# Two heads' keys in one contraction in the last layer of a fused cross-attention kernel

## The chip, the cores and the metric

The kernel runs on the 8 cores of one Trainium2 chip, all with the same program. Each core takes 16 of the 128 batches (64 tokens of 128 features each), so nothing passes between cores. The metric is the device time of the slowest core in microseconds.

## The reference

Two layers run one behind the other; all arithmetic is float32. The first has three blocks. Self-attention and cross-attention have 16 heads of 64. Then comes a gated feed-forward block. The second, called the last layer here, is a cross-attention with 8 heads of 128 and a final norm.

```
x = attention(norm(x), norm(x)) + x           # 16 heads of 64, keys from x
x = attention(norm(x), context) + x           # 16 heads of 64, keys from the context (64 x 96 per batch)
h, gate = split(norm(x) @ w_geglu.T + b)      # 512 each
x = (h * gelu(gate)) @ w_ffout.T + b + x
# last layer, 8 heads of 128
score = (x @ Wq)(context @ Wk).T / sqrt(128), masked;  w = softmax(score)
out = concat_heads(w @ (context @ Wv)) @ Wo + x
return (out - mean) * rsqrt(var + eps) * gamma + beta
```

## The kernel before

A core's 1024 rows are four groups (g = 0 to 3) of 4 batches, 256 tokens, 2 tiles of 128 rows. Twelve attention steps v run one behind the other: 0 to 3 self-attention of the four groups, 4 to 7 cross-attention, 8 to 11 the last layer; the feed-forward block of group f runs beside step f + 6. A step has two units, u = 2v and 2v + 1, of two batches each, and four stages s = 0 to 3. The order in which each engine takes its work is written out by hand: every engine loops over v and s and calls the same helpers. Two lists, `first_half(v, s)` and `second_half(v, s)`, say which results pass through the ring, four PSUM banks that TensorE fills in turn (`ring_filled`, `ring_empty`, `ring_release`). A bank can be filled again when the copy out of it four uses earlier is done.

In a unit of the last layer TensorE computes scores (`scores`) into `ps_s`. VectorE takes the maximum and subtracts it (`shift`), ScalarE takes the exponential (`exps`), VectorE sums and takes reciprocals (`sums`), and GpSimd multiplies (`weigh`). TensorE transposes the weights through the ring (`turn`). They are copied to `pt`. TensorE computes the values through the ring (`values`; the projections of value and output are folded into one weight, `fold_vo`). They are copied to `vt`, and `heads_out` multiplies weights and values. Because the output projection is folded in, the sum over heads is the output row itself.

Before the change the scores of a unit lie so that a head's parity c is the upper or lower half of the partitions. The transposed weights then have the keys of one batch (e) in each half. `heads_out` contracts 64 keys of one head at a time. It leaves four partial sums, two parities by two batches, in `ps_o` (for the last unit, 23, in `ps_s`). `last_residual` adds the two parities and the rows of x, in four VectorE instructions for a group. For the last two groups (`joined`) x comes in by an identity product on TensorE, ScalarE copies the odd heads out (`odd_heads`), and VectorE adds the even ones. The last group is done by tiles: `TAIL_NORMS`, with `norm_stats`, `root` on GpSimd, `centre`, `scale_out`, and a DMA for each tile.

All copies of values to `vt` are ScalarE's (`on_act`), and so are all copies of weights to `pt` in the last layer. The feed-forward rows (`ffn_head`) are transposed by TensorE, scaled in PSUM by VectorE (`scale_rows`), copied as a high half by ScalarE (`high`) and as a low half by VectorE (`low`), and the gate products need both. In the steps of the last layer VectorE scales them ahead of the sums of that stage and takes the low half right behind the sums (`soon`); in the other steps both come behind the sums and the copies of that stage.

A float32 product is two instructions on TensorE; a product of high and low halves is three of one pass.

Of the kernel before, what the change touches and what calls it, by code (L numbers as in the profile page):

```python
# [14 lines left out]
P = 128  # L15
# [5 lines left out]
TPG = TOK // P  # L21
# [67 lines left out]
def pv_total(u):  # L89
    return 4 * (u + 1)  # L90
# [4 lines left out]


def joined(v):

    return LAST_STEP - 1 <= v <= LAST_STEP
# [140 lines left out]
def on_act(use):  # L240
# [6 lines left out]
    if use[0] == "turn":  # L247
        return not narrow(use[1]) or use[2] == 0
    return use[0] == "value"
# [19 lines left out]
def build(nc, t, out):  # L269
    with ExitStack() as stack:  # L270
# [105 lines left out]
        half_added, odd_copied, resid_done = sem("half_added"), sem("odd_copied"), sem("resid_done")  # L376
# [24 lines left out]
        def last_bank(u):  # L401

            return ps_s if u == UNITS - 1 else ps_o

        def odd_total(g, tiles):

            return 2 * (g + 1 - (NG - 1) + tiles[0])
# [25 lines left out]
        def fold_parts(use):  # L433
# [7 lines left out]
            mm = [(ps[:, k, :], wv_last[:, 4 * c + k, :], wo_last[:, 4 * c + k, :]) for k in range(4)]  # L441
# [70 lines left out]
        def _(pe):  # L512
# [77 lines left out]
            def scores(u):  # L590
# [23 lines left out]
                for m in range(4):  # L614
                    for e in range(2):
                        for c in range(2):
                            b, h, at = 2 * p + e, 2 * m + c, p * HALF + (2 * m + e) * SEQ
                            mm = pe.matmul(ps_s[64 * c:64 * c + 64, at:at + SEQ], yt[0:a.kw + 1, par, b, h * SEQ:(h + 1) * SEQ],  # L618
                                           kt[0:a.kw + 1, tokens(v, b, 1)], start=True, stop=True)
                            if (m, e) == (3, 1):  # L620
                                mm.then_inc(scores_done, 1)
# [27 lines left out]
            def heads_out(u):  # L649
# [17 lines left out]
                if p == 0:  # L667
                    wait(pe, resid_done, group(v))
                if u == UNITS - 1:
                    pe.wait_ge(shifted, UNITS)  # L670
                if joined(v):
                    for e in range(2):
                        part = slice(64 * e, 64 * e + 64)
                        pe.matmul(last_bank(u)[0:64, e * HALF + p * D:e * HALF + (p + 1) * D], ident[part, part],
                                  x[part, group(v) * TPG + p, :], start=True, stop=False)
                for m in range(4):
                    for e in range(2):
                        for c in range(2):
                            part, h, at = slice(64 * e, 64 * e + 64), 2 * m + c, (2 * m + c) * SEQ
                            mm = pe.matmul(last_bank(u)[64 * c:64 * c + 64, e * HALF + p * D:e * HALF + (p + 1) * D],  # L680
                                           pt[part, u % 2, at:at + SEQ], vt[part, u % 2, h * D:(h + 1) * D],
                                           start=(m == 0 and (c == 1 or not joined(v))), stop=(m == 3))
                            if m == 3:
                                mm.then_inc(pv_done, 1)
# [116 lines left out]
        def values_out(eng, copy, use):  # L801
# [4 lines left out]
            copy(vt[:, u % 2, h * HALF:(h + 1) * HALF], ring_bank(use)[:, :]).then_inc(ring_release(use), 1)  # L806

        @block.scalar
        def _(act):
# [48 lines left out]
            def odd_heads(v, tiles):  # L858

                g, n, at = group(v), len(tiles), tiles[0] * D  # L860
                act.wait_ge(pv_done, pv_total(2 * v + tiles[-1]))
                for e in range(2):
                    copy(flat(orow[64 * e:64 * e + 64, g, tiles[0]:tiles[0] + n, :]),
# [432 lines left out]
```

## Time and profile before

| | |
|---|---|
| median of three runs | 250.56 us (250.47 to 250.88) |
| the profiled execution's own time | 250.75 us |
| its span on the slowest core | 249.0 us (cores: 248.1 to 249.0) |
| TensorE busy, share of the span | 96% |
| VectorE, ScalarE, GpSimd | 70%, 63%, 35% |
| mean granted TensorE clock, by core | 0.873 to 0.880 |
| mean DMA rate | 37 GB/s |

The span runs from the first to the last instruction of the slowest core, and the rest of the execution's time lies around it. The share of busy time is a mean over stages with different limits. The granted clock is a share of full speed, 2.4 GHz. A step's number is not in the trace; it follows from the order of the lines.

### The profile page before, as it was taken

Reading aid. Unit: us, or ns where it says so; the run is one execution under the profiler, and the core shown is the slowest. Engines: PE = TensorE matmul, PEld = TensorE weight load, DVE = VectorE, ACT = ScalarE, POOL = GpSimd, SP = SyncE. Lnnn points to the kernel's source line nnn. Section 1 sums busy time; section 2 is a strip of 40 time slices with the busy share of each in tenths; the row PEclk is TensorE's granted clock in tenths of the full one; section 3 lists DMA queues with packets and bytes.
Section 4 is the critical chain, followed back from the end, with each engine's and each line's share of the span. In section 5 each row is a group of like instructions: output and inputs, shape, how many; then the busy total and the mean of one; then the engine's idle time right before and its main releaser. Section 6 shows DMA issues by size and latency. Waiting matters only on the chain.

```text
span 249.0 us, 8784 instructions; the slowest of 8 cores (248.1 to 249.0 us)
## 1 busy us (share of the span) xinstructions
PE 239.6 (96%) x3820; PEld 222.0 (89%) x3820; DVE 175.3 (70%) x366; ACT 156.1 (63%) x273; POOL 87.2 (35%) x94
## 2 busy tenths in 40 slices
PE   7899999999999999999999999998999999999991
PEld 7888999999998999999999999997999998998881
DVE  2877597477668837856794982669489476878985
ACT  3667976787577666757656784836916915824381
POOL 2048727628423540642133240225132411231342
PEclk9988888888888888888888888888999999999999
DMA  7599051043023000000000000000000000000002
GB/s 125 96 278 244 13 140 33 4 127 89 3 66 109 3 3 0 3 3 4 1 3 3 3 3 3 0 3 3 3 3 4 0 3 0 4 3 21 3 3 65
DMA packets 5768, 9.16 MB, mean 37 GB/s; under 512 B 1473, under 2 KB 3521, under 8 KB 5730
## 3 DMA queue, kind: packets, MB, share of 16 engines
q1 hardware_dynamic: 5730, 8.60, 13.5%
q8 instruction: 30, 0.49, 0.8%
q14 instruction: 8, 0.07, 0.1%
HBM read 8.07 MB, written 0.52 MB: 35 GB/s over the span
## 4 chain that ended last, share of the span: by engine, by line
PE 88%; DVE 8%; issue 1%; ACT 1%; POOL 1%; POOLq 0%; DVEq 0%; ACTq 0%
PE ps_ring L254 15%; PE ps_ring L255 14%; PE ps_ring L256 14%; PE ps_ring L697 10%; PE ps_o L660 7%; PE ps_ring L629 7%; PE ps_s L603 7%; PE ps_ring L563 3%; PE ps_s L618 3%; PE ps_o L515 2%; PE ps_ring L539 2%; PE ps_o L680 2%; PE ps_ring L532 1%; DVE prob L1098 1%; DVE smax L1091 1%
## 5 line engine op out<-in xcount | busy, mean ns | idle before, releaser
L1223 POOL TENSOR_TENSOR prob<-prob,ssum 128x1024 f32<-128x1024 f32 (+1 forms) x24 | 38.9, 1620 | 86.9 <-DVE ssum L1105 86.9
L811 ACT ACTIVATE qk<-ps_ring 128x512 f32<-128x512 f32 (+1 forms) x66 | 39.2, 595 | 20.9 <-PE ps_ring L256 20.8
L811 ACT ACTIVATE vt<-ps_ring 128x512 f32<-128x512 f32 x48 | 27.9, 597 | 6.0 <-PE ps_ring L256 5.7
L1091 DVE TENSOR_REDUCE smax<-ps_s 128x16 f32<-128x1024 f32 (+1 forms) x24 | 25.0, 1041 | 8.9 <-PE ps_s L603 7.1
L1103 DVE TENSOR_REDUCE ssum<-prob 128x16 f32<-128x1024 f32 (+1 forms) x24 | 24.7, 1031 | 4.8 <-ACT prob L841 4.7
L841 ACT ACTIVATE prob<-prob 128x1024 f32<-128x1024 f32 (+1 forms) x24 | 21.9, 914 | 9.6 <-DVE prob L1098 9.5
L1098 DVE TENSOR_TENSOR prob<-ps_s,smax 128x1024 f32<-128x1024 f32 (+1 forms) x24 | 25.1, 1044 | 0.7
L629 PE MATMUL ps_ring<-ident,prob 128*128 128x128 f32 x160 | 24.0, 296 | 0.0
L1001 DVE TENSOR_TENSOR ot_lo<-ps_o,ot_hi 128x512 fp32r<-128x512 f32 x32 | 20.4, 680 | 4.4 <-ACT ot_hi L811 4.3
L660 PEld LDWEIGHTS ps_o<-pt,vt 64*64 64x64 f32 x1024 | 18.4, 149 | 4.7 <-issue 3.6
L811 ACT ACTIVATE ot_hi<-ps_o 128x512 fp32r<-128x512 f32 x32 | 17.3, 593 | 8.1 <-PE ps_o L660 7.7
L254 PE MATMUL ps_ring<-xt_hi,w_self_lo 128*128 128x256 f32 x64 | 20.3, 317 | 0.8 <-DVE xt_lo L945 0.7
L660 PE MATMUL ps_o<-pt,vt 64*64 64x64 f32 x1024 | 20.7, 238 | 0.4 <-DVE ot_lo L1001 0.3
L629 PEld LDWEIGHTS ps_ring<-ident,prob 128*128 128x128 f32 x160 | 20.2, 151 | 0.7 <-POOL prob L1223 0.2
L603 PE MATMUL ps_s<-qk 64*64 64x64 f32 x1024 | 20.3, 238 | 0.3 <-ACT qk L811 0.3
L603 PEld LDWEIGHTS ps_s<-qk 64*64 64x64 f32 x1024 | 18.8, 152 | 1.0 <-ACT qk L811 0.5
L1208 POOL TENSOR_TENSOR varp<-moments,eps 128x2 f32<-128x2 f32 x12 | 2.9, 238 | 47.8 <-DVE moments L964 47.8
L256 PE MATMUL ps_ring<-xt_hi,w_self_hi 128*128 128x256 f32 x64 | 19.1, 298 | 0.0
L255 PE MATMUL ps_ring<-xt_lo,w_self_hi 128*128 128x256 f32 x64 | 19.1, 298 | 0.0
L930 DVE TENSOR_SCALAR ps_ring<-ps_ring,raw_a 128x256 f32<-128x256 f32 x12 | 6.5, 543 | 16.3 <-PE ps_ring L532 16.3
L922 DVE COPY pt<-ps_ring 128x512 f32<-128x512 f32 x16 | 10.9, 682 | 9.7 <-PE ps_ring L629 9.5
L811 ACT ACTIVATE pt<-ps_ring 128x512 f32<-128x512 f32 x24 | 14.3, 597 | 5.0 <-PE ps_ring L629 4.0
(147 smaller groups left out, 673.3 us busy)
## 6 DMA issues: line engine op xcount, KB each, us to landing
wo_raw<-in_wo SPq DMA_DIRECT2D x2, 512.0 KB, 6.3
raw_a<-in_wqk SPq DMA_DIRECT2D x3, 256.0 KB, 6.5
raw_a<-in_wv SPq DMA_DIRECT2D x1, 512.0 KB, 6.4
raw_b<-in_wq SPq DMA_DIRECT2D x1, 512.0 KB, 7.0
raw_a<-in_wq SPq DMA_DIRECT2D x1, 512.0 KB, 3.3
raw_b<-in_w_geglu SPq DMA_DIRECT2D x1, 512.0 KB, 3.4
raw_b<-in_wo SPq DMA_DIRECT2D x1, 512.0 KB, 6.9
kt<-in_ctx SPq DMA_DIRECT2D x1, 384.0 KB, 5.8
```

The costliest lines, as they stand in the source:

```text
L254: pe.matmul(out, w_lo, v_hi, start=True, stop=False)
L255: pe.matmul(out, w_hi, v_lo, start=False, stop=False)
L256: return pe.matmul(out, w_hi, v_hi, start=False, stop=True)
L603: mm = pe.matmul(ps_s[64 * c:64 * c + 64, r * HALF + (2 * m + e) * SEQ:r * HALF + (2 * m + e + 1) * SEQ], qk[part, par, 2 * m + c, at:at + ...
L629: last = pe.transpose(ring_bank(use)[:, m * P:(m + 1) * P], prob[:, u % 2, at:at + P], ident[:, :])
L660: mm = pe.matmul(ps_o[64 * r:64 * r + 64, e * HALF + j * SEQ:e * HALF + (j + 1) * SEQ], vt[part, u % 2, h * 64:(h + 1) * 64], pt[part, u % ...
L697: last = pe.matmul(ps, wo[w][:, j, :], ot[o][:, j, :], start=(count == 0), stop=(count == 23))
L811: return act.activation(dst, src, ACT.Copy)
L1091: dve.tensor_reduce(top, ps, AX_X, ALU.max).then_inc(max_done, 1)
L1098: dve.tensor_tensor(p, ps, top.unsqueeze(2).to_broadcast([P, a.heads, SEQ]), ALU.subtract).then_inc(shifted, 1)
L1103: dve.tensor_reduce(total, p, AX_X, ALU.add).then_inc(sum_done, 1)
L1223: pool.tensor_tensor(p, p, ssum[:, u % 2, 0:a.heads].unsqueeze(2).to_broadcast([P, a.heads, SEQ]), ALU.mult).then_inc(prob_ready, 1)
```

## The change

The last layer's scores put the batch e, not the head's parity, on the halves of the partitions, so that the transposed weights hold the keys of heads 2m and 2m + 1 in 128 partitions. `heads_out` contracts both at once, 8 products for a unit instead of 16, and the sum over all heads is complete in PSUM, one half of `ps_o` for a group (`last_rows`; the last tile in `ps_s`). The values have to lie likewise. `fold_vo` is ordered by parity, and each half of a unit's values is copied in two pieces of 64 partitions, which move the parity h to its half. From group 2 on, VectorE makes the copies of the second half (units 20 to 22); ScalarE keeps the rest. The residual of groups 0 to 2 is one VectorE instruction. The last group takes x by an identity product over 128 rows, and its norm reads PSUM. The copy of unit 23's weights to `pt` goes from ScalarE to VectorE. In step 7, too, VectorE scales the feed-forward rows ahead of the sums. The diff, without what was only removed along with these:

```diff
 def pv_total(u):
-    return 4 * (u + 1)
+    return 4 * min(u + 1, NARROW_UNITS) + 2 * max(u + 1 - NARROW_UNITS, 0)
...
-        return not narrow(use[1]) or use[2] == 0
-    return use[0] == "value"
+        return use[2] == 0 if narrow(use[1]) else use[1] < UNITS - 1
+    return use[0] == "value" and (use[1] < 2 * (LAST.first + 2) or use[2] == 0 or use[1] == UNITS - 1)
...
+        def last_rows(g, tiles):
+            if (g, tiles[0]) == (NG - 1, TPG - 1):
+                return ps_s[:, 0:D]
+            at = g % 2 * HALF + tiles[0] * D
+            return ps_o[:, at:at + len(tiles) * D]
...
-            mm = [(ps[:, k, :], wv_last[:, 4 * c + k, :], wo_last[:, 4 * c + k, :]) for k in range(4)]
+            mm = [(ps[:, k, :], wv_last[:, 2 * k + c, :], wo_last[:, 2 * k + c, :]) for k in range(4)]
...
-                for m in range(4):
+                for h in range(a.heads):
                     for e in range(2):
-                        for c in range(2):
-                            b, h, at = 2 * p + e, 2 * m + c, p * HALF + (2 * m + e) * SEQ
-                            mm = pe.matmul(ps_s[64 * c:64 * c + 64, at:at + SEQ], yt[0:a.kw + 1, par, b, h * SEQ:(h + 1) * SEQ],
+                        b, at = 2 * p + e, p * HALF + h * SEQ
+                        mm = pe.matmul(ps_s[64 * e:64 * e + 64, at:at + SEQ], yt[0:a.kw + 1, par, b, h * SEQ:(h + 1) * SEQ],
...
                 if p == 0:
-                    wait(pe, resid_done, group(v))
+                    wait(pe, resid_done, group(v) - 1)
...
-                if joined(v):
-                    for e in range(2):
-                        part = slice(64 * e, 64 * e + 64)
-                        pe.matmul(last_bank(u)[0:64, e * HALF + p * D:e * HALF + (p + 1) * D], ident[part, part],
-                                  x[part, group(v) * TPG + p, :], start=True, stop=False)
+                rows = last_rows(group(v), [p])
+                if v == LAST_STEP:
+                    pe.matmul(rows, ident[:, :], x[:, group(v) * TPG + p, :], start=True, stop=False)
                 for m in range(4):
                     for e in range(2):
-                        for c in range(2):
-                            part, h, at = slice(64 * e, 64 * e + 64), 2 * m + c, (2 * m + c) * SEQ
-                            mm = pe.matmul(last_bank(u)[64 * c:64 * c + 64, e * HALF + p * D:e * HALF + (p + 1) * D],
-                                           pt[part, u % 2, at:at + SEQ], vt[part, u % 2, h * D:(h + 1) * D],
+                        at = m * P + e * SEQ
+                        mm = pe.matmul(rows[64 * e:64 * e + 64, :], pt[:, u % 2, at:at + SEQ],
+                                       vt[:, u % 2, e * HALF + m * D:e * HALF + (m + 1) * D],
+                                       start=(m == 0 and v < LAST_STEP), stop=(m == 3))
...
+            for e in range(2):
+                ins = copy(vt[64 * h:64 * h + 64, u % 2, e * HALF:(e + 1) * HALF], ring_bank(use)[64 * e:64 * e + 64, :])
+            ins.then_inc(ring_release(use), 1)
...
-                    if (v, s) == (LAST_STEP, 1):
-                        odd_heads(v - 1, range(TPG))
-                    if (v, s) == (LAST_STEP + 1, 2):
-                        for m in TAIL_NORMS:
-                            odd_heads(v - 1, norm_tiles(m))
...
+                if m in TAIL_NORMS:
+                    rows = {k: last_rows(NG - 1, [k]) for k in norm_tiles(m)}
+                    dve.wait_ge(pv_done, pv_total(2 * LAST_STEP + norm_tiles(m)[0]))
...
+                    src = last_rows(NG - 1, [k]) if m in TAIL_NORMS else rows[:, k, :]
...
+            def last_residual(v):
+                g = group(v)
+                dve.wait_ge(pv_done, pv_total(2 * v + 1))
                 ring_read(dve, [("down", g)])
+                dve.tensor_tensor(flat(orow[:, g, :, :]), last_rows(g, range(TPG)), flat(rows_of(g)), ALU.add).then_inc(resid_done, 1)
...
-                        soon = [("ffn_head", f)] if s == 1 and f is not None and attn(v) is LAST else []
+                        soon = [("ffn_head", f)] if s == 1 and f is not None and late(v) else []
...
+                            elif use[0] == "value" and not on_act(use):
+                                values_out(dve, copy, use)
```

## Rows read from the trace of the kernel before

**Rows 1.** The head of the page, with part 1: busy us of each engine.

```profile
span 249.0 us, 8784 instructions; the slowest of 8 cores (248.1 to 249.0 us)
...
PE 239.6 (96%) x3820; PEld 222.0 (89%) x3820; DVE 175.3 (70%) x366; ACT 156.1 (63%) x273; POOL 87.2 (35%) x94
```

**Rows 2.** Waits of TensorE: us in total, times, longest.

```profile
PE ps_ring L254 <- DVE fxt_lo L945: 0.8, 1, 0.8
```

**Rows 3.** Windows: us, busy by engine, then granted clock, DMA share, GB/s.

```profile
14.00:15.00 1.00, 0.74 (x16) 0.47 (x19) 0.95 (x2) 0.60 (x1) 0.00 (x0) 0.81 0.84 202
...
17.00:169.00 152.00, 152.00 (x2520) 142.04 (x2518) 105.40 (x191) 104.30 (x180) 60.21 (x55) 0.81 0.14 39
169.00:172.60 3.60, 2.46 (x130) 2.29 (x129) 3.05 (x7) 1.40 (x4) 1.87 (x2) 0.81 0.02 5
...
175.00:200.00 25.00, 24.97 (x353) 23.52 (x352) 16.29 (x35) 17.26 (x31) 6.55 (x7) 1.00 0.01 2
200.00:232.00 32.00, 32.00 (x432) 28.77 (x430) 25.11 (x62) 15.30 (x29) 6.71 (x9) 1.00 0.02 6
```

**Rows 4.** Timeline of step 7, TensorE then VectorE: start, us, instruction, idle before.

```profile
168.56 0.49 PE L532 MATMUL ps_ring<-ident,xrow 128*128 128x128 f32 x2
...
170.47 1.29 PE L603 MATMUL ps_s<-qk 64*64 64x64 f32 x64
172.57 0.42 PE L254 MATMUL ps_ring<-fxt_hi,w_self_lo 128*128 128x256 f32 x1 [0.81 <-DVE fxt_lo L945]
...
169.15 1.21 DVE L1103 TENSOR_REDUCE ssum<-prob 128x16 f32<-128x1024 f32 x1
...
171.11 0.53 DVE L930 TENSOR_SCALAR ps_ring<-ps_ring,raw_a 128x256 f32<-128x256 f32 x1
172.09 0.42 DVE L945 TENSOR_TENSOR fxt_lo<-ps_ring,fxt_hi 128x256 fp32r<-128x256 f32 x1 [0.45 <-ACT fxt_hi L811]
```

**Rows 5.** Timeline of the end, by engine: ScalarE, VectorE, TensorE.

```profile
241.43 0.62 ACT L811 ACTIVATE pt<-ps_ring 128x512 f32<-128x512 f32 x1
...
241.25 0.58 DVE L993 SCALAR_TENSOR_TENSOR orow<-orow,rstd,vecs 128x128 f32<-128x128 f32 x2
241.75 0.61 DVE L984 SCALAR_TENSOR_TENSOR orow<-orow,moments,vecs 128x128 f32<-128x128 f32 x2
...
244.81 0.29 DVE L960 BATCH_NORM_STATS2 stats<-orow 128x6 f32<-128x128 f32 x1
...
242.54 1.09 PE L680 MATMUL ps_s<-vt,pt 64*64 64x128 f32 x30
```

**Rows 6.** Timeline of TensorE in step 8.

```profile
202.40 1.10 PE L680 MATMUL ps_o<-vt,pt 64*64 64x128 f32 x32
203.43 2.05 PE L563 MATMUL ps_ring<-wf_t,hidden 128*128 128x128 f32 x16
205.41 1.15 PE L618 MATMUL ps_s<-kt,qk 97*64 97x64 f32 x32
```

**Rows 7.** Timeline of step 9: ScalarE, VectorE, TensorE.

```profile
208.98 1.07 ACT L811 ACTIVATE vt<-ps_ring 128x512 f32<-128x512 f32 x2
...
211.02 0.38 ACT L811 ACTIVATE fxt_hi<-ps_ring 128x256 fp32r<-128x256 f32 x1 [0.50 <-DVE ps_ring L930]
...
211.72 0.37 DVE L945 TENSOR_TENSOR fxt_lo<-ps_ring,fxt_hi 128x256 fp32r<-128x256 f32 x1
...
212.44 0.39 PE L254 MATMUL ps_ring<-fxt_hi,w_self_lo 128*128 128x256 f32 x1
```

**Rows 8.** Timeline of VectorE in step 10.

```profile
226.68 0.64 DVE L922 COPY qk<-ps_ring 96x512 f32<-96x512 f32 x1
227.24 1.10 DVE L993 SCALAR_TENSOR_TENSOR orow<-orow,rstd,vecs 128x128 f32<-128x128 f32 x2
228.65 0.69 DVE L1091 TENSOR_REDUCE smax<-ps_s 128x8 f32<-128x512 f32 x1 [0.31 <-PE ps_s L618]
...
229.99 0.86 DVE L1030 TENSOR_TENSOR orow<-ps_o,x_rows 64x256 f32<-64x256 f32 x2
```

More of the change, by code:

```diff
@@ L805, in values_out @@
                 eng.wait_ge(pv_done, pv_total(u - 2))
-            copy(vt[:, u % 2, h * HALF:(h + 1) * HALF], ring_bank(use)[:, :]).then_inc(ring_release(use), 1)
+            if narrow(u):
+                copy(vt[:, u % 2, h * HALF:(h + 1) * HALF], ring_bank(use)[:, :]).then_inc(ring_release(use), 1)
+                return
+            for e in range(2):
+                ins = copy(vt[64 * h:64 * h + 64, u % 2, e * HALF:(e + 1) * HALF], ring_bank(use)[64 * e:64 * e + 64, :])
+            ins.then_inc(ring_release(use), 1)
         @block.scalar
@@ L856, in projection_out @@
                 copy(projt[:, :], ring_bank(use)[:, 0:TOK]).then_inc(ring_release(use), 1)
[L858 to L863, printed above, removed]
-                         last_bank(2 * v + tiles[-1] if n < TPG else 2 * v)[64:128, e * HALF + at:e * HALF + at + n * D]).then_inc(odd_copied, 1)
             split_self(0)
@@ L880, in _ @@
                             turn_out(act, copy, use)
-                        elif use[0] == "value":
+                        elif use[0] == "value" and on_act(use):
                             values_out(act, copy, use)
@@ L959, in norm_stats @@
                 for k in norm_tiles(m):
-                    dve.bn_stats(stats[:, k, :], rows[:, k, :]).then_inc(stat, 1)
+                    dve.bn_stats(stats[:, k, :], rows[k] if m in TAIL_NORMS else rows[:, k, :]).then_inc(stat, 1)
                 dve.wait_ge(stat, stats_total(m))
@@ L983, in centre @@
                 for k in norm_tiles(m):
-                    ins = dve.scalar_tensor_tensor(out=rows[:, k, :], in0=rows[:, k, :], scalar=moments[:, stat_set(m), k, 0:1], in1=vecs[:, 0, :],
+                    src = last_rows(NG - 1, [k]) if m in TAIL_NORMS else rows[:, k, :]
+                    ins = dve.scalar_tensor_tensor(out=rows[:, k, :], in0=src, scalar=moments[:, stat_set(m), k, 0:1], in1=vecs[:, 0, :],
                                                    op0=ALU.subtract, op1=ALU.mult)
@@ L1009, in residual @@
                 dve.tensor_tensor(xs, ring_bank(use)[:, 0:TOK], xs, ALU.add).then_inc(ring_release(use), 1)
-            def last_residual(v, tiles):
-                g, n = group(v), len(tiles)
-                dve.wait_ge(pv_done, pv_total(2 * v + tiles[-1]))
+            def last_residual(v):
+                g = group(v)
+                dve.wait_ge(pv_done, pv_total(2 * v + 1))
                 ring_read(dve, [("down", g)])
-                at = tiles[0] * D
-                bank = last_bank(2 * v + tiles[-1] if n < TPG else 2 * v)
-                if joined(v):
-                    for e in range(2):
-                        dst = flat(orow[64 * e:64 * e + 64, g, tiles[0]:tiles[0] + n, :])
-                        dve.wait_ge(odd_copied, odd_total(g, tiles) + e + 1)
-                        ins = dve.tensor_tensor(dst, bank[0:64, e * HALF + at:e * HALF + at + n * D], dst, ALU.add)
-                    ins.then_inc(resid_done, 1)
-                    return
-                for c in range(2):
-                    for e in range(2):
-                        rows = slice(64 * e, 64 * e + 64)
-                        dst = flat(orow[rows, g, tiles[0]:tiles[0] + n, :])
-                        ins = dve.tensor_tensor(dst, bank[64 * c:64 * c + 64, e * HALF + at:e * HALF + at + n * D],
-                                                dst if c else flat(x[rows, g * TPG + tiles[0]:g * TPG + tiles[0] + n, :]), ALU.add)
-                        if c == 0:
-                            ins.then_inc(half_added, 1)
-                    if c == 0:
-                        dve.wait_ge(half_added, 2 * (g + 1))
-                ins.then_inc(resid_done, 1)
+                dve.tensor_tensor(flat(orow[:, g, :, :]), last_rows(g, range(TPG)), flat(rows_of(g)), ALU.add).then_inc(resid_done, 1)
             def products(use):
@@ L1151, in _ @@
                         if (v, s) == (LAST_STEP, 1):
-                            last_residual(v - 1, range(TPG))
+                            last_residual(v - 1)
                         for use in second_half(v, s):
@@ L1157, in _ @@
                                 turn_out(dve, copy, use)
+                            elif use[0] == "value" and not on_act(use):
+                                values_out(dve, copy, use)
                             elif use[0] in ("head", "ffn_head") and use not in soon:
```

24 lines of the change are left out of this document (8 added, 16 removed).

## The prediction

> **What bounds the kernel now.** The reading starts with the head of the page: TensorE is busy 239.6 of 249.0 us [rows 1]. So an edit is worth something where it shortens TensorE's work, takes away one of its waits, or shortens a stretch in which it is not the bound. The list of its waits shows one of size behind the start, 0.8 us for `fxt_lo`, the low half of a feed-forward block's rows [rows 2]. The windows place it: from 17 to 169 us TensorE is busy 152.00 of 152.00 us, and from 169 to 172.6 only 2.46 of 3.60 [rows 3]. The reader should see the clock column of the same rows too. It is 0.81 (between the two levels, 1.2 and 2.4 GHz) through the long stretch, and 1.00 (the 2.4 GHz level) from 175 us on, with TensorE as busy as before. The timelines give the causes. In step 7 the scores of unit 15 end at 170.47 + 1.29 = 171.76, and the gate products wait until 172.57 for a VectorE queue that runs sums, scaling and low half one behind the other [rows 4]. In the last two steps no feed-forward work is left to fill TensorE, and the end hangs on a relay: weights, transposes, copies to `pt`, the last value product (ended 242.54 + 1.09 = 243.63), copies of odd heads, residual, norm [rows 5].
>
> **The change, part by part.**
>
> *Feed-forward rows sooner (step 7).* VectorE is free for `scale_rows` where it now starts the sums, at 169.15; that span begins under the tail of the instruction before, so I take 169.25. The transposes that it waits for were issued ahead of the value product and are done by then. Scaling 0.53 (to 169.8), ScalarE's high half beside the sums, sums 1.21, reciprocal about 0.2 (to 171.2), low half 0.42: `fxt_lo` at about 171.65 against 172.51 now [rows 4]. TensorE's scores end at 171.76, so the 0.81 goes; if scaling is 0.2 late, 0.1 of it stays. What is queued behind: the sums of unit 14 end 0.55 later, and GpSimd's weighting and TensorE's transposes of that unit behind them, but TensorE takes those only after twelve gate products, six value products and a projection of 24. One query copy comes about 1 later; its bank is wanted after the gate products. I cost both at nothing; without that cover they would cost 0.55 and 1. The gain is less than 0.81, because the clock rises just behind the stall: if it rises at the same moment whatever TensorE does, the 0.8 us are filled at 0.81, which is 0.65. I take -0.65 (bounds -0.8 and -0.5).
>
> *Two heads' keys at once.* A unit's value product is now 32 instructions of 64x64 on 128 columns, four in the array at once. The timeline has them from 202.40 to 203.43, where the next line begins: 32 ns each [rows 6]. The new one is 16 instructions, 128 rows by 64 columns, on the same 128 columns. No row shows that shape; two bound it. A 128x128 one on 128 columns takes (205.41 - 203.43) / 16 = 124 ns, so without overlap 1.98 us a unit; the scores, 97 rows by 64 columns in alternating halves, take 1.15 / 32 = 36 ns on 64 columns, so 72 ns on 128 and 1.15 us a unit [rows 6]. Both old forms scale with columns over tiles in flight, so the nearest is the scores' form: 16 x 62 to 72 = 1.0 to 1.15 against 1.03. I take no change; low bound 0.5 a unit (16 at 32 ns), high 1.98. The scores themselves keep number and shape.
>
> The Trainium skill speaks against this edit: "TensorE: Matmul & The Clock Gate", part 3 on packing, says a weight load overlaps running matmuls only where the row group differs, which it never does in the new form. The scores' 36 ns disagree, since they use all row groups as well and run twice as fast as one tile alone. By the rule a unit would be near the 1.98 us above, by the row 1.1.
>
> *Double value copies.* Each half of a late unit's values is now two 64-partition copies, and a copy's time goes with columns. On ScalarE two cost 1.07, so steps 8 and 9 gain about 2 x 1.0 us each. In step 9 ScalarE's queue then reaches `fxt_hi` about 0.45 later (0.50 of idle time is there), which moves `fxt_lo` from 211.72 by at most 0.4; TensorE starts the gates at 212.44, 0.35 after `fxt_lo` ends now [rows 7]. Cover for all but 0.05. I take 0; were the cover gone, 0.45 a step.
>
> *Step 10 on VectorE.* Removed: the residual of group 1 as four instructions at 0.43, now one: -1.3. Added: two copies each of units 20 and 21 at 0.56 to 0.64: +2.2 to +2.6. Between them lie 0.31 of idle time ahead of the maximum, and output scaling that took 1.10 beside GpSimd's weighting and 0.58 elsewhere, so up to 0.5 comes back by starting later [rows 5, 8]. Left: 0.1 to 0.5, in front of the last query copy, which TensorE's last scores wait for. I take +0.15.
>
> *The end.* VectorE's list in step 11 loses the wait for ScalarE's odd heads and one residual add, gains two copies, and then the copy of unit 23's weights, which stood on ScalarE at 241.43 and now stands behind the centring at 241.75 [rows 5]. With +0.7 for that: it starts at about 242.4 and ends at 243.1. The last value product therefore starts at 243.1 instead of 242.4; with its identity product (two 128x128 instructions, 0.25) and 1.03 to 1.15 it ends at about 244.5, against 243.63. Behind it ScalarE's copies and the two adds are gone: statistics begin 0.07 after it, 244.55 against 244.81 [rows 5]. From there the chain is the same. So -0.26 (bounds -0.9, if the copy finds room earlier, and +0.5, if GpSimd's weighting slows the queue).
>
> Groups 0 to 2 write other PSUM halves now, so a value product no longer waits for the residual before; the trace shows no TensorE wait there, so nothing is gained.
>
> Sum: -0.65 + 0 + 0 + 0.15 - 0.26 = -0.76. The profiled execution took 250.75 for its span of 249.0, 0.19 over the median; so 249.99 on its own scale and 250.56 - 0.76 = 249.8 for the median.
>
> **The rivals.** *Eaten up (no gain).* If VectorE's copies cost 0.64 and more and output scaling stays at 1.10, step 10 loses 0.6 to 0.8 in place of 0.15, and the end, which hangs on the same queue, another 0.3: 250.4 to 250.8, up to 251.4. For it: the copy's longer figure, and that TensorE already waits for that query copy. Against: the idle time and the shorter residuals.
>
> *The clock stays low (slower).* The rise to 1.00 comes within a microsecond of the only gaps of TensorE in 152 us [rows 3, 4]. If the gap is what lifts it, filling the largest gap keeps 0.81 to the end. TensorE's 25 and 32 us of windows from 175 to 232 would be 1/0.81 as long, +13.4, less the gains of 0.8 and 0.3: about 263. For it: that coincidence. Against: from 14 to 15 us TensorE stood still for 0.26 us at 0.81 and nothing rose, and behind 175 us it is as busy as before without falling back [rows 3]; and a gap of 0.3 ahead of the scores stays. It decides if `PEclk` is still 0.81 at 180 us. The same page of the Trainium skill, part 1, says that a peak-current limit holds a die at 13/16 while dense matmuls on its cores last; by that rule this rival would come true, and the trace agrees on the 0.81 but not on what follows 175 us.
>
> *The product doesn't overlap (slower).* At 1.98 us a unit, 0.95 more for units 16 to 19, 22 and 23 and some 0.5 for unit 20: +6, so about 255. Against it speak the scores' 36 ns.
>
> *The product is twice as fast.* At 32 ns an instruction it saves 0.5 for units 16 to 19 and 23: about 248. The scaling with columns speaks against it.
>
> **How the numbers follow.** The forecast, 0.52: 249.8, its own range 249.2 to 250.4. Eaten up, 0.22. Clock, 0.16. No overlap, 0.04. Twice as fast, 0.06. Leaving out the clock and the product without overlap, 0.20 together, the range is 248.0 to 251.4. About 0.2% (0.5 us) is what a measurement of this kernel tells from no change. Faster than 250.06: 0.41 of the forecast's chance and 0.06 = 0.47. Within: 0.11 of the forecast's and 0.14 of eaten up = 0.25. Slower than 251.06: 0.08 + 0.16 + 0.04 = 0.28.
>
> **What would show it.** TensorE's wait for `fxt_lo` gone from the list and step 7's gates right behind the scores; `PEclk` 1.00 from about 173 us; a late value product of 16 instructions in 1.0 to 1.15 us; ScalarE about 2 us busier in each of steps 8 and 9, and TensorE without a new wait there; the last query copy of step 10 no more than 0.5 later against TensorE's work before it; the last value product held by VectorE's copy to `pt`, and statistics following it at once. The prediction is wrong if the clock rises late, if the product takes 2 us, or if a ring bank that ScalarE now frees 1 us later holds TensorE in steps 8 and 9.

## The result, and the profile of the changed kernel

The changed kernel takes 251.56 us (median of 8) where the kernel before, run beside it, takes 250.66: a ratio of 1.0036, with a 95% interval of 1.0022 to 1.005. It is slower by about 0.9 us; 249.8 had been forecast, and 251.4 was the upper end of the range. The profiled execution took 251.36 us.

The head of the changed kernel's page, the lines that answer to [rows 1]:

```profile
span 249.6 us, 8501 instructions; the slowest of 8 cores (249.0 to 249.6 us)
...
PE 240.9 (97%) x3680; PEld 222.6 (89%) x3680; DVE 175.6 (70%) x362; ACT 160.6 (64%) x276; POOL 87.0 (35%) x94
```

TensorE's waits behind 100 us (us in total, times, longest), against [rows 2]:

```profile
PE ps_s L614 <- DVE qk L911: 1.2, 1, 1.2
PE ps_s L671 <- DVE pt L911: 0.5, 1, 0.5
...
PE ps_ring L250 <- DVE fxt_lo L934: 0.2, 1, 0.2
```

Windows, columns as in [rows 3]:

```profile
169.00:172.60 3.60, 3.49 (x136) 3.44 (x137) 3.57 (x7) 2.64 (x5) 1.69 (x1) 0.81 0.02 5
...
175.00:200.00 25.00, 24.95 (x355) 23.44 (x353) 16.17 (x35) 17.97 (x31) 6.73 (x7) 1.00 0.01 2
200.00:232.00 32.00, 31.78 (x360) 28.39 (x362) 23.93 (x57) 18.65 (x33) 6.65 (x9) 1.00 0.02 6
232.00:249.60 17.60, 11.68 (x156) 8.98 (x153) 14.09 (x45) 5.96 (x11) 6.49 (x11) 1.00 0.08 24
```

In step 7 TensorE is now busy 3.49 of 3.60 us, against 2.46 [rows 3], and its wait of 0.8 us for `fxt_lo` is gone. The wait of 0.2 that bears the same name lies in step 9. The clock is 1.00 behind 175 us. So the first edit did what it should. What is new are waits on VectorE: 1.2 us for the last query copy, and 0.5 for unit 23's weights.

The clock column is a share of 2.4 GHz, as in [rows 3]. The timeline of the changed kernel's step 7, VectorE and TensorE, against [rows 4]:

```profile
168.89 0.54 DVE L919 TENSOR_SCALAR ps_ring<-ps_ring,raw_a 128x256 f32<-128x256 f32 x1
169.34 1.21 DVE L1077 TENSOR_REDUCE ssum<-prob 128x16 f32<-128x1024 f32 x1
170.75 0.36 DVE L934 TENSOR_TENSOR fxt_lo<-ps_ring,fxt_hi 128x256 fp32r<-128x256 f32 x1
...
170.20 1.29 PE L599 MATMUL ps_s<-qk 64*64 64x64 f32 x64
171.42 0.42 PE L250 MATMUL ps_ring<-fxt_hi,w_self_lo 128*128 128x256 f32 x1
```

`fxt_lo` is done at 171.11, and TensorE goes from the scores to the gates without idle time. Then steps 8 and 9 (ScalarE, then TensorE), against [rows 6, 7]:

```profile
195.17 2.41 ACT L813 ACTIVATE vt<-ps_ring 64x512 f32<-64x512 f32 x4
197.60 1.28 ACT L843 ACT_TABLE_LOAD   x1
198.89 0.63 ACT L843 ACTIVATE prob<-prob 128x512 f32<-128x512 f32 x1
199.55 0.39 ACT L813 ACTIVATE projt<-ps_ring 128x256 f32<-128x256 f32 x1
...
208.38 2.40 ACT L813 ACTIVATE vt<-ps_ring 64x512 f32<-64x512 f32 x4
...
208.38 1.18 ACT L813 ACTIVATE vt<-ps_ring 64x512 f32<-64x512 f32 x2
...
215.85 1.20 ACT L813 ACTIVATE vt<-ps_ring 64x512 f32<-64x512 f32 x2
...
199.69 0.28 PE L252 MATMUL ps_ring<-fxt_hi,w_self_hi 128*128 128x256 f32 x1
199.99 0.39 PE L250 MATMUL ps_ring<-fxt_hi,w_self_lo 128*128 128x256 f32 x1
...
201.81 1.09 PE L676 MATMUL ps_o<-vt,pt 128*64 128x128 f32 x16
202.84 0.38 PE L559 MATMUL ps_ring<-wf_t,hidden 128*128 128x128 f32 x1
...
209.62 0.44 PE L528 MATMUL ps_ring<-ident,xrow 128*128 128x128 f32 x2
...
212.18 0.39 PE L250 MATMUL ps_ring<-fxt_hi,w_self_lo 128*128 128x256 f32 x1 [0.17 <-DVE fxt_lo L934]
...
217.10 0.39 PE L250 MATMUL ps_ring<-fxt_hi,w_self_lo 128*128 128x256 f32 x1
```

Three things are to be seen. The new value product takes 1.09 us, and the next line begins 1.03 after it: the old product's figures [rows 6]. Four 64-partition copies take 2.40 us, 0.60 each, where two of 128 partitions took 1.07 [rows 7]. And the two products at 199.69 and 199.99 show a stall that no list of waits has: their starts lie 0.30 apart, where such products follow one another after 0.12 elsewhere in this step. By the ring's order the second needs a bank that comes free when ScalarE has copied `projt`, at 199.94, behind the values, a table load and an exponential. The modelled ends of the matmuls cover the gap, so it is read from the starts. Two more such gaps end 0.05 to 0.06 behind ScalarE's pieces themselves: the transposes at 209.62 start behind the second piece of the four at 208.38 (the line of two there is their first half and ends at 209.56), and the gate product at 217.10 behind the last piece of the unit after it (215.85 + 1.20 = 217.05). By TensorE's starts, set against those of the kernel before, the four places (199.99, 209.62, 212.18 with its 0.17 for `fxt_lo`, 217.10) cost about 0.27, 0.19, 0.15 and 0.27 us. That these banks are the cause is argued from the ring's order and the ends; experiment 3 tests it.

The last two steps (VectorE, then TensorE), against [rows 5, 8]:

```profile
226.80 1.39 DVE L911 COPY vt<-ps_ring 64x512 f32<-64x512 f32 x2
...
228.83 0.60 DVE L987 SCALAR_TENSOR_TENSOR orow<-orow,rstd,vecs 128x128 f32<-128x128 f32 x2
...
230.79 1.39 DVE L911 COPY vt<-ps_ring 64x512 f32<-64x512 f32 x2
232.21 0.42 DVE L1010 TENSOR_TENSOR orow<-ps_o,x_rows 128x256 f32<-128x256 f32 x1
...
233.38 0.64 DVE L911 COPY qk<-ps_ring 96x512 f32<-96x512 f32 x1
...
240.00 1.39 DVE L911 COPY vt<-ps_ring 64x512 f32<-64x512 f32 x2
...
243.25 0.69 DVE L911 COPY pt<-ps_ring 128x512 f32<-128x512 f32 x1
...
245.57 0.30 DVE L953 BATCH_NORM_STATS2 stats<-ps_s 128x6 f32<-128x128 f32 x1 [0.69 <-PE ps_s L676]
...
234.07 2.09 PE L614 MATMUL ps_s<-kt,qk 97*64 97x64 f32 x64 [1.18 <-DVE qk L911]
...
243.99 0.49 PE L671 MATMUL ps_s<-x_rows,ident 128*128 128x128 f32 x2 [0.50 <-DVE pt L911]
244.41 1.09 PE L676 MATMUL ps_s<-vt,pt 128*64 128x128 f32 x16
```

A pair of copies takes VectorE 1.39 us. Two of them stand ahead of the query copy at 233.38, and TensorE's last scores wait 1.18 for it. Unit 23's weights begin their copy at 243.25, and the last product ends at 245.5.

**A measure for the experiments.** Profiles differ by some tenths of a microsecond before the last layer begins, so I count from the start of unit 16's scores, the first of the last layer, to the end of VectorE's last instruction. Within one kernel this stretch agrees to 0.08 us over the eight cores of a profile, and it begins about 9 us or more behind the clock's rise. These are its ends on the slowest core, in the changed kernel and in the one before:

```profile
184.59 1.15 PE L614 MATMUL ps_s<-kt,qk 97*64 97x64 f32 x32
...
247.23 0.35 DVE L987 SCALAR_TENSOR_TENSOR orow<-orow,rstd,vecs 128x128 f32<-128x128 f32 x1 [0.25 <-POOL rstd L1187]
```

```profile
185.46 1.15 PE L618 MATMUL ps_s<-kt,qk 97*64 97x64 f32 x32
...
246.46 0.35 DVE L993 SCALAR_TENSOR_TENSOR orow<-orow,rstd,vecs 128x128 f32<-128x128 f32 x1 [0.25 <-POOL rstd L1210]
```

That is 247.58 - 184.59 = 62.99 against 246.81 - 185.46 = 61.35. The table has the middle of the cores, and where in the stretch TensorE starts the later scores (us from its beginning).

| kernel | scores of 18 | of 19 | of 20 | of 21 | of 22 and 23 | stretch |
|---|---|---|---|---|---|---|
| before (the rows sooner alone: the same) | 19.93 | 25.87 | 36.22 | 41.94 | 48.05 | 61.35 |
| changed | 20.25 | 26.34 | 37.13 | 42.75 | 49.50 | 63.02 |
| values in one piece, all late units | 19.92 | 25.76 | 36.05 | 41.66 | 47.51 | 60.04 |
| one piece, units 16 to 19 | 19.91 | 25.75 | 36.04 | 41.65 | 48.40 | 61.90 |
| one piece, units 20 to 23 | 20.25 | 26.34 | 37.14 | 42.75 | 48.61 | 61.15 |
| pieces that start on the same partitions | 19.97 | 25.94 | 36.38 | 41.99 | 48.56 | 61.98 |
| other shares | 19.91 | 26.00 | 36.52 | 42.13 | 48.16 | 61.67 |
| late values all on ScalarE | 20.25 | 26.34 | 37.15 | 42.76 | 49.92 | 63.78 |

The changed kernel loses 0.91 us by the scores of unit 20 (steps 8 and 9), 0.54 more by those of 22 and 23 (step 10), and 0.22 in the rest: 1.67. The first edit gains about 0.85 ahead of the stretch, which leaves 0.8; the medians differ by 0.9.

### The profile page after: what moved, and what is told of

Read it like the earlier page. It is cut to its first block, busy times and chain, and to the rows that moved or that the text cites. A ratio compares the mean times of both kernels' runs of the same rounds, so it can differ in the third digit from the quotient of the medians.

```text
span 249.6 us, 8501 instructions; the slowest of 8 cores (249.0 to 249.6 us)
## 1 busy us (share of the span) xinstructions
PE 240.9 (97%) x3680; PEld 222.6 (89%) x3680; DVE 175.6 (70%) x362; ACT 160.6 (64%) x276; POOL 87.0 (35%) x94
## 4 chain that ended last, share of the span: by engine, by line
PE 85%; DVE 10%; issue 2%; ACT 1%; POOLq 0%; POOL 0%; DVEq 0%
PE ps_ring L250 15%; PE ps_ring L252 13%; PE ps_ring L251 13%; PE ps_ring L693 10%; PE ps_o L656 8%; PE ps_s L599 7%; PE ps_ring L625 7%; PE ps_ring L559 3%; PE ps_o L511 2%; PE ps_ring L535 2%; DVE vt L911 2%; PE ps_s L614 1%; DVE prob L1072 1%; PE ps_ring L528 1%; DVE smax L1065 1%
## 5 line engine op out<-in xcount | busy, mean ns | idle before, releaser
L813 ACT ACTIVATE vt<-ps_ring 128x512 f32<-128x512 f32 (+1 forms) x58 | 34.2, 593 | 6.0 <-PE ps_ring L252 5.6
L911 DVE COPY pt<-ps_ring 128x512 f32<-128x512 f32 x17 | 11.7, 687 | 9.9 <-PE ps_ring L625 9.6
L813 ACT ACTIVATE pt<-ps_ring 128x512 f32<-128x512 f32 x23 | 13.7, 598 | 5.8 <-PE ps_ring L625 4.6
```

The source lines that it names most:

```text
L813: return act.activation(dst, src, ACT.Copy)
```

## The experiments

Each ratio is to the kernel before, run on the same chip. Two chips were used: number 6 for experiments 2 and 4, for units 16 to 19 alone in 3 and for the first run of 6, and number 13 for all others. Diffs are against the changed kernel unless it says otherwise.

**1. The rows sooner, alone and undone.** The kernel before with the first edit only:

```diff
-soon = [("ffn_head", f)] if s == 1 and f is not None and attn(v) is LAST else []
+soon = [("ffn_head", f)] if s == 1 and f is not None and late(v) else []
```

> The kernel before with one edit: in step 7, too, VectorE scales the feed-forward rows ahead of the sums. Queue theory (the changed kernel gains this stall and loses it again behind the pieces of the values on ScalarE and VectorE): the 0.81 us wait for fxt_lo goes, nothing is lost, 250.66 - 0.6 = 250.05 us. Clock theory (the gap in step 7 lifts the granted clock, so that without it the clock rises later): the rise stays 1.5 us later than in the kernel before, some 0.3 us of the gain go, 250.35 us.

Measured: 249.81 us, ratio 0.9975 (0.9952 to 0.9997). It was run once more beside the last runs of experiment 5:

> The kernel before with the feed-forward rows sooner alone, for a comparison on one chip: 0.9975 of the kernel before, about 249.8 us, and 61.34 us in that stretch.

Again 249.81, ratio 0.9966 (0.9954 to 0.9978), and a stretch of 61.35. The same line undone in the changed kernel:

> The changed kernel with that one edit undone, so the gap in step 7 is there again. Queue theory: the changed kernel plus 0.6, about 252.1 us, with the ring waits in steps 8 and 9 and the late query copy as before. Clock theory: the clock rises at 173 us again instead of 174.7, 0.3 us of the 0.6 come back, about 251.85 us.

Measured: 252.37, ratio 1.0066 (1.0049 to 1.0083), a stretch of 63.0 as in the changed kernel, and the wait is back:

```profile
PE ps_s L614 <- DVE qk L911: 1.2, 1, 1.2
PE ps_ring L250 <- DVE fxt_lo L934: 1.0, 2, 0.8
```

The edit is worth 0.8 to 0.9 us both ways, where 0.6 had been expected, and doesn't touch what follows. The kernel before with this edit alone is also the fastest of this study that computes the whole reference.

**2. Does a gap lift the clock?** The kernel before with five extra reductions into a spare tile ahead of step 6's low half:

```diff
+if use == ("ffn_head", 0):
+    for i in range(5):
+        dve.tensor_reduce(scrap[:, 4 * i:4 * i + 4], ps.rearrange("p (q j) -> p q j", j=SEQ), AX_X, ALU.max)
 dve.tensor_tensor(lo, ps, hi, ALU.subtract).then_inc(ring_release(use), 1)
```

> The kernel before with five extra VectorE reductions (their results unused) ahead of the low half of step 6, which leave TensorE without work for about 1.5 us at 146.5 to 148 us. Clock theory (a gap of TensorE lifts the clock): the granted clock rises from 0.81 to 1.00 within 2 us of that gap, about 25 us earlier than now, and the kernel becomes some 3 us faster. Otherwise: it rises 159 to 162.5 us after its fall, as in all runs so far, with or without the gap in step 7, and the time is that of before plus 1.5.

One execution took 252.31 us. Its windows over the gap and behind it:

```profile
146.50:148.00 1.50, 0.59 (x36) 0.44 (x28) 1.50 (x5) 1.48 (x3) 1.36 (x2) 0.81 0.00 0
152.00:165.00 13.00, 13.00 (x174) 12.24 (x176) 5.27 (x14) 6.85 (x11) 2.75 (x3) 0.81 0.01 1
```

TensorE stood still for 0.9 us and the clock stayed at 0.81. It rose at 172 us, as in this chip's other profiles. Over the cores of each profile that show a rise it lies at 171.7 to 172.7 us in the four kernels on that chip, and at 173.2 to 175.7 in the twelve runs on the other. Step 7's gap makes no difference there: with it (experiment 1, undone) the rise comes at 173.8 to 175.5, without it (the changed kernel, run again) at 173.6 to 175.4. So neither the gap nor its absence moves the clock, and the rival falls.

**3. The values in one piece.** One 128-partition copy instead of two of 64, in all late units (the diff), and then under a condition on the unit in 16 to 19 alone and in 20 to 23 alone. It takes the same instructions but for the copies, and leaves values in the wrong half of the partitions, so these kernels are for measuring only:

```diff
-for e in range(2):
-    ins = copy(vt[64 * h:64 * h + 64, u % 2, e * HALF:(e + 1) * HALF], ring_bank(use)[64 * e:64 * e + 64, :])
-ins.then_inc(ring_release(use), 1)
+copy(vt[:, u % 2, h * HALF:(h + 1) * HALF], ring_bank(use)[:, :]).then_inc(ring_release(use), 1)
```

> The changed kernel with each half of a late unit's values copied in one instruction of 128 partitions, by the same engine; a head's values are then left in the other half's place, so the values that the product contracts are not those of the reference. Queue theory: the waits of TensorE in steps 8 and 9 go (0.75 us), the last query copy of step 10 is no longer late (0.65), the copy of unit 23's weights comes 0.7 earlier and lets the last product start up to 0.5 earlier: 251.56 - 1.9 = 249.7 us. Product theory (the 128x64 products cost TensorE more in place): no change, 251.5 us.

> The changed kernel with the values of units 16 to 19 alone (steps 8 and 9, all ScalarE's) copied in one instruction for each half, in the other half's place; the values that these four units contract are then not those of the reference. Queue theory: TensorE's ring waits in steps 8 and 9 and the 0.2 us wait for fxt_lo in step 9 go, 0.75 us; step 10 and the end stay late: 251.56 - 0.75 = 250.8 us. If the whole gain of the one-piece copies came from VectorE's list, 251.5 us.

> Units 20 to 23 copy their values in one instruction of 128 partitions, units 16 to 19 in two pieces as in the changed kernel (head values of units 20 to 23 land in the other half's place, so the output isn't the reference's). With one piece everywhere the kernel was at 0.9951 of the one before, with one piece in units 16 to 19 alone at 0.9982, the changed kernel at 1.0036. If the losses of steps 8 and 9 and those of steps 10 and 11 simply add, this one gains 0.0031 on the changed kernel, 0.8 us: about 250.7. If the lateness that steps 8 and 9 leave is what the last steps are late by, this one gains next to nothing, 251.3. If steps 10 and 11 make up for what came before them whichever it was, it gains more than 1 us: 250.3 or less.

Measured: 249.56 us, ratio 0.9951 (0.9938 to 0.9965); 250.14, 0.9982 (0.9972 to 0.9992), better than expected; 250.86, 1.0009 (0.9998 to 1.002). With one piece everywhere TensorE's waits in the last layer are these alone, as before the change:

```profile
PE ps_s L614 <- DVE qk L909: 0.3, 1, 0.3
```

The four gaps of steps 8 and 9 are gone from TensorE's starts, too, with units 16 to 19 in one piece. By the stretch the pieces cost 63.02 - 60.04 = 2.98 us: 1.12 in units 16 to 19, 1.87 in units 20 to 23, and the two add up to 2.99. So the two pieces account for all of the loss and more: without them the rest of the change would gain 1.31 in the stretch. The times of the first and the third show less, for a reason that experiment 6 gives: from VectorE's last end to the end of the span they take 2.6 to 3.3 us, and the second, like the changed kernel, 2.0 to 2.1.

**4. Why two pieces cost more than their columns.** Both pieces read and write the same 64 partitions (half of the values copied are another batch's):

```diff
+rows = slice(64 * h, 64 * h + 64)
 for e in range(2):
-    ins = copy(vt[64 * h:64 * h + 64, u % 2, e * HALF:(e + 1) * HALF], ring_bank(use)[64 * e:64 * e + 64, :])
+    ins = copy(vt[rows, u % 2, e * HALF:(e + 1) * HALF], ring_bank(use)[rows, :])
```

> The changed kernel with pieces of the same number and size, but the two pieces of a half are read from the same 64 partitions and written to the same 64 partitions, so that only the first of them starts elsewhere than the copy before it; the values that the product contracts are then not those of the reference. Held-copy theory (a copy that starts at another quarter of the partitions than the one before waits for its end, so nothing of it overlaps): every second copy overlaps again by 0.1 us, ScalarE's four take 2.15 us instead of 2.40, VectorE's two 1.29 instead of 1.39, the waits in steps 8 to 10 shrink in part, 251.1 us. Half-height theory (copies of 64 partitions never overlap): 2.40 and 1.39 as before, 251.5 us.

Measured: 250.27, ratio 0.9995 (0.9985 to 1.0005), by the ratios a gain of 1.0 on the changed kernel, where 0.45 had been expected. ScalarE's fours and VectorE's pairs became shorter:

```profile
187.92 2.16 ACT L814 ACTIVATE vt<-ps_ring 64x512 f32<-64x512 f32 x4
...
225.82 1.30 DVE L912 COPY vt<-ps_ring 64x512 f32<-64x512 f32 x2
```

That is 0.24 less for four copies (2.40) and 0.09 for two (1.39), with nothing changed but the partitions where they start. Only the second copy of each pair gains, as the first still starts elsewhere than the copy before it. Taken singly, a copy that starts alike begins 0.48 to 0.50 us behind the one before it on ScalarE and 0.62 on VectorE, while that one still runs. One that starts elsewhere begins about 0.60 and 0.70 behind, when that one has ended. So copies that start at different partitions don't overlap, and the same ones that start alike do. The stretch of 61.98 gives 1.04 of the 2.98 to the holds that this run takes away. The other 1.94 is the doubled number of copies together with the holds that are left, which no run tells apart. The Trainium skill has a rule for VectorE: by "VectorE: DVE Perf Modes", section "Two Vector instructions with no wait between them", an instruction is held when its input or output starts in another quadrant (32 partitions) than the last one that VectorE read from or wrote to that memory, and a held instruction starts only when all earlier ones have finished. VectorE's 1.39 and 1.30 agree. The page speaks of VectorE alone; ScalarE's 2.40 and 2.16 show the same.

**5. Who copies.** VectorE takes the second half of units 17, 19, 21 and 22, ScalarE the rest; then ScalarE takes all late values; then the same but for units 17 and 19; then that with unit 23's weights on ScalarE:

```diff
-return use[0] == "value" and (use[1] < 2 * (LAST.first + 2) or use[2] == 0 or use[1] == UNITS - 1)
+return use[0] == "value" and (use[2] == 0 or use[1] not in (17, 19, 21, 22))   # other shares
+return use[0] == "value"                                                       # all on ScalarE
+return use[0] == "value" and (use[2] == 0 or use[1] not in (17, 19))           # all but 17 and 19
```

> The changed kernel with other shares of the same pieces: VectorE takes the second half of the values of units 17, 19, 21 and 22, where its queue has idle time, and ScalarE the rest, unit 20's second half among it. Queue theory: TensorE's ring waits of steps 8 and 9 shrink from 0.75 to 0.2 us and the query copy of step 10 comes 0.6 earlier: 251.56 - 1.2 = 250.35 us. Product or clock theory: no change, 251.5 us.

> ScalarE copies every late unit's values, all four pieces, VectorE none. From the start of unit 16's scores on TensorE to the end of VectorE's last instruction the kernel before takes 61.35 us, the changed kernel 63.02, with one piece in units 20 to 23 alone 61.15. If steps 10 and 11 lose their 1.87 us because the pieces stand in VectorE's queue, ScalarE, which is busy 6 of the last 17.6 us, has room for them, and this kernel takes about 61.2 to 61.6 there: 249.7 to 250.2 us. If it is the pieces themselves that come late, whichever engine copies them, ScalarE's three added pairs of 1.2 us take the place of VectorE's 1.4, and it stays near 62.8: 251.2.

> The same, and VectorE copies the second half of units 17 and 19. Where VectorE took halves of units 17, 19, 21 and 22 the stretch took 61.67 us, against 63.02. If the queue theory holds for ScalarE in steps 8 and 9 too, half of the 1.12 us that these steps lose comes back, 0.3 to 0.6 under the run with all of it on ScalarE: about 60.9 to 61.2, 249.4 to 249.7 us. If VectorE's pairs of 1.4 us are in the way in steps 8 and 9 as well, nothing is gained or 0.3 lost.

> The same as the one with halves of units 17 and 19 on VectorE, and unit 23's weights copied by ScalarE, which gained 0.18 us in that stretch where it was made alone. If ScalarE has room at the end: another 0.2 less, about 249.3 us. If its queue is full with unit 23's values, up to 0.5 more.

Measured: 250.24 (0.9981, 0.9971 to 0.9991), 252.48 (1.0077, 1.0048 to 1.0106), 252.70 (1.0079, 1.0049 to 1.0108) and 252.20 (1.0067, 1.0048 to 1.0087); stretches of 61.67, 63.78, 63.18 and 63.60. With all on ScalarE the waits of TensorE and one of VectorE are:

```profile
PE ps_o L671 <- ACT pt L813: 1.1, 1, 1.1
PE ps_s L614 <- DVE qk L911: 0.9, 1, 0.9
PE ps_o L676 <- ACT pt L813: 0.6, 1, 0.6
```

```profile
233.06 0.69 DVE L1077 TENSOR_REDUCE ssum<-prob 128x8 f32<-128x512 f32 x1 [2.71 <-ACT prob L843]
```

My theory that only VectorE's queue was in the way fell. ScalarE was busy 6 of the last 17.6 us, but its pieces then stand ahead of the exponential: VectorE's sums wait 2.71 for it, and the query copy behind them starts 49.24 us into the stretch, later still than the changed kernel's 48.79. Free time in a queue is no cover if the short work that others wait for stands behind the long. Sharing helps where each engine takes one pair: TensorE reaches unit 18's scores at 19.91 in place of 20.25. Units 17 and 19 shared bring 0.60 in the stretch, as expected, but on top of a kernel that was already slower, so the expected times (249.3 to 249.7) were missed by 3 us. The last run loses 0.42 of it again: ScalarE starts unit 23's weights at 243.99, behind that unit's pieces, and TensorE waits 0.3 for them. The time of the third of these kernels holds some of the longer end of experiment 6 (2.5 to 3.1 us behind VectorE's last instruction), so its stretch is the better figure.

**6. Unit 23's weights on ScalarE again, and a longer end.** One line:

```diff
-return use[2] == 0 if narrow(use[1]) else use[1] < UNITS - 1
+return not narrow(use[1]) or use[2] == 0
```

> The changed kernel with the copy of unit 23's weights back on ScalarE. Queue theory: ScalarE is done with that unit's values at 243.1 and would end this copy at 243.7, VectorE ends it at 243.9 now, so 0.2 us, 251.35 us. If the place of that copy were what the end lost, 0.5 us and more, 251.0 us or less.

Measured: 252.33, ratio 1.0069 (1.0057 to 1.0081), a miss. The copy ended sooner, but VectorE's last instruction began 0.60 after the one it waits for, not 0.25, on all eight cores, and SyncE waited 2.0 to 2.2 us for the last output on six of them (1.3 and 1.5 on the others), not 1.2 to 1.3. To see whether that is due to the copy or to where the programs fall in their loads of instructions, one or three tiny writes of VectorE were added at the start. These two and the changed kernel ran on chip 13, the first run on chip 6.

```diff
+for i in range(1):        # or 3
+    dve.memset(spare[:, i:i + 1], 0.0)
 dve.wait_ge(x_first, 16)
```

> The copy of unit 23's weights on ScalarE as in the run before of that kind, and one tiny write of VectorE (128 partitions, one element) added at the start, in place of the copy that VectorE lost. There the copy ended 0.33 us sooner than in the changed kernel, and yet VectorE began its last instruction 0.35 us later after GpSimd than in the changed kernel, on every core, and the last output took 2.2 us instead of 1.2 to land, in the same stretch as a load of instructions on the DMA engines. If these two are an accident of where VectorE's program falls in its loads of instructions, the added instruction moves it, and the time is 0.2 to 0.3 us under the changed kernel: about 251.2. If ScalarE's copy costs it by itself, the time stays at 252.3.

> The same with three tiny writes of VectorE at the start, so that its copy and the two waits ahead of it are made up for in number. If where VectorE's program falls in its loads of instructions decides, either this one or the one with one write shows the last instruction of VectorE 0.25 us after the one before and the last output landed in 1.2 us, and a time of about 251.2; if ScalarE's copy costs it by itself, both stay at 252.3.

> The changed kernel itself, so that the others of this job have it on their own chip: about 1.0036 of the kernel before, that is 251.4 us if the kernel before takes 250.5.

Measured: 251.48 (1.0040, 1.0018 to 1.0062) with one write, 251.39 with three (without a ratio), and 251.49 for the changed kernel (1.0031, 1.0016 to 1.0046). VectorE's last instruction without the writes, and with one:

```profile
247.26 0.35 DVE L987 SCALAR_TENSOR_TENSOR orow<-orow,rstd,vecs 128x128 f32<-128x128 f32 x1 [0.60 <-POOL rstd L1187]
```

```profile
247.35 0.35 DVE L990 SCALAR_TENSOR_TENSOR orow<-orow,rstd,vecs 128x128 f32<-128x128 f32 x1 [0.25 <-POOL rstd L1190]
```

And a DMA queue's share while the last output goes out, without the writes (247.5 to 248 us), and with one (247 to 247.5, before it goes out):

```profile
q14 instruction: 1, 0.01, 21.0%
```

```profile
q14 instruction: 1, 0.01, 3.8%
```

With a tiny instruction at the start the time is 0.7 us lower by the ratios (1.0069 and 1.0040). So the copy doesn't cost it by itself: that is shown, also by the last run of experiment 5, which has this copy and no write, and ends as the changed kernel does (0.25 on all cores, then 2.0 to 2.1). That the write alone moved it isn't shown, as no kernel ran with and without it on one chip. What goes with the longer end is a load of instructions. It takes 21% of that half microsecond beside the last output, where it lies half a microsecond sooner and takes 3.8% in the kernel with one write. The traces of all 18 runs agree on this. In the four kernels with a longer wait for the last output, on both chips (this one, the first and third of experiment 3 and the third of experiment 5), the load starts 0.3 to 1.0 us after VectorE's last instruction has ended, takes 0.4 to 1.7, and the last packet of the output is through 1.2 to 2.5 after that end, within one kernel latest where the load is longest. In all others none lies there (it starts before that end or over 3 us behind it), and the packet is through after 1.2 to 1.4. Which delays which, and why VectorE's last instruction itself is 0.35 late in this kernel alone, stays open. The copy itself gives 0.18 to 0.21 in the stretch (62.84 and 62.81), which the times, 251.4 to 251.5, don't resolve. I expected 0.2 to 0.3. The first and third kernels of experiment 3 are therefore worth about 1 us more than their times say.

## Why the prediction was wrong

*Rows sooner (-0.65).* Right. It measured about -0.85 (0.9966 with 0.9954 to 0.9978, so 0.55 to 1.15, which doesn't exclude 0.65). `fxt_lo` was ready at 171.11, where the scores before it start 0.27 sooner than in the kernel before; by that one's times it is 171.38, against the 171.65 forecast. No 0.1 was left of the wait. The late copies behind it cost nothing that a run shows.

*Two heads' keys at once (0).* Right: 1.09 us a unit, within the 1.0 to 1.15 forecast. The Trainium skill's rule on weight loads ("TensorE: Matmul & The Clock Gate", part 3), that they overlap running matmuls only in another row group, would by the prediction's estimate have given 1.98. The 1.09 doesn't agree with it; the scores' row was the better guide. The rivals of no overlap and of twice the speed fell with it.

*Double value copies (0).* **This step failed.** Its price was set by the row of copies of 128 partitions: two in 1.07, so about 2.1 for four. They took 2.40, because consecutive pieces don't overlap (experiment 4). Worse, "cover for all but 0.05" was worked out at one place, `fxt_hi` in step 9, where the wait that came is indeed short (0.17 us). What was late were ring banks: the projection's in step 8, which ScalarE frees behind the pieces and a table load of 1.28 us, and those of the values themselves in step 9. The prediction named this as what would make it wrong, and took it at nothing: it measured 0.91 by the scores of unit 20, and all of that goes with the values in one piece.

*Step 10 on VectorE (+0.15).* Mis-sized: +0.54. A pair took 1.39, not 1.12 to 1.28, so two of them 2.78 where 2.2 to 2.6 was reckoned. The scaling that took 1.10 [rows 8] fell to 0.60, and the idle time ahead of the maximum was used up, as forecast; the rest stood in front of the query copy.

*The end (-0.26).* Wrong in sign: +0.22. The list of VectorE had another pair of 1.39 in it, and the weights' copy began 58.66 us into the stretch (243.25 - 184.59), where the 242.4 forecast is 56.94 in the kernel before; 1.45 of the difference had come from steps 8 to 10. That the end is shorter by itself is right: with the values in one piece, TensorE's scores of 22 and 23 start 0.54 sooner than before, and the stretch ends 1.31 sooner. Putting the weights' copy on VectorE cost 0.18 of it.

Sum by stages: -0.85 + 0.91 + 0.54 + 0.22 = +0.82, with +0.9 measured. Steps 10 and 11 went nearly as "eaten up" had it (0.6 to 0.8 and 0.3 forecast; 0.54 and 0.22 came), though the scaling didn't stay at 1.10. The measured time lay above the range because the loss of steps 8 and 9 was in no case. *The clock* was no danger: the rise was a coincidence with the gap. Two rivals' sums don't come out as stated: with 6.2 for the product without overlap 249.8 becomes 256, not 255, and with 2.6 gained by the product at twice the speed it becomes 247.2, not 248. Neither bears on what was measured.

## What to carry to other kernels

A copy split into pieces that start on different partitions costs more than its columns: from start to start about 0.60 us instead of 0.48 to 0.50 for 512 columns on ScalarE, 0.70 instead of 0.62 on VectorE, on top of being twice as many. When work is added to a queue, go through everything that stands behind it there, small copies that free a bank first, and ask of each what waits for it; a look at one consumer is no proof of cover. And test the parts of a change apart: here a one-line reordering gains 0.3% and the larger edit beside it loses 0.7% (1.0066 without that line).

## What the runs showed of the hardware

That consecutive copies on ScalarE don't overlap when their start partitions differ (2.40 us for four, against 2.16 when every second one starts as the one before it). That a load of instructions on the DMA queue at the very end goes with a last output that is held by up to 0.9 us (2.2 against 1.3), in four kernels of 18 runs on two chips; kernels that differ by a few instructions differ in where it falls, and comparisons of 0.3% can hang on it (1.0069 against 1.0040, measured on different chips). And that the clock's rise to 1.00, in the profiles where it had fallen, went with the chip and not with the kernel (171.7 to 172.7 us on one, 173.2 to 175.7 on another), whether TensorE had a gap there or none.
